# Cross-attention with a mixture of experts: four key blocks projected ahead of the mask, queries stored once per part, the full context loaded last

**Profiler page.** The page is one execution under the profiler, slowest core; times in us unless marked ns, Lnnn a source line. Parts: engine busy times, 40 slices in busy tenths (PEclk is TensorE's granted clock), DMA queues, the critical chain, the costliest instruction groups (busy, mean ns, idle before and its releaser), DMA issues.

```text
span 484.9 us, 13170 instructions
## 1 busy us (share of the span) xinstructions
PE 379.5 (78%) x3471; PEld 199.2 (41%) x3471; DVE 336.8 (69%) x500; ACT 235.7 (49%) x411; POOL 145.3 (30%) x396
## 2 busy tenths in 40 slices
PE   0264530559999999999999999898328999999996
PEld 0154420112323322323232222223226898888886
DVE  5683320979999999999889999512568655564653
ACT  1100250027888888888888878575103323322321
POOL 9991100134454454454445445321000000000000
PEclk9965555559999999999999999889666999999999
DMA  7996185000000000000000000030000011111101
GB/s 224 352 281 219 42 168 109 22 19 10 19 22 23 24 19 18 17 19 23 24 22 22 17 18 17 23 91 1 1 0 0 2 46 44 45 45 45 45 0 43
DMA packets 32671, 26.40 MB, mean 54 GB/s; under 512 B 4262, under 2 KB 30670, under 8 KB 32494
## 3 DMA queue, kind: packets, MB, share of 16 engines
q1 hardware_dynamic: 28845, 22.16, 16.0%
q10 hardware_dynamic: 3616, 3.48, 3.2%
q0 software_dynamic: 160, 0.13, 0.3%
HBM read 21.26 MB, written 4.28 MB: 53 GB/s over the span
## 4 chain that ended last, share of the span: by engine, by line
PE 60%; DVE 20%; issue 8%; DMA 3%; SPq 2%; POOL 2%; ACT 2%; DVEq 1%; POOLq 1%; ACTq 0%
PE PS L848 14%; PE PS L724 11%; PE PS L709 10%; PE PS L859 9%; PE PS L692 9%; DVE tile_max L983 8%; PE PS L648 2%; DMA k_scr<-k_parts 2%; SPq L286 2%; POOL k_max L463 2%; DVE maxT L996 1%; PE PS L625 1%; ACT ctx_all L580 1%; DVE st L898 1%; DVE unit_max L991 1%
## 5 line engine op out<-in xcount | busy, mean ns | idle before, releaser
L983 DVE TENSOR_REDUCE tile_max<-PS 128x1024 f32 x160 | 189.1, 1213 | 34.7 <-PE PS L692 32.0
L580 ACT ACTIVATE ctx_all<-PS 128x512 f32<-128x512 f32 x320 | 179.1, 595 | 47.3 <-PE PS L709 43.3
L709 PE MATMUL PS<-q_st,k_exp 64*128 64x512 bf16 x320 | 108.4, 390 | 4.1 <-ACT ctx_all L580 2.1
L692 PE MATMUL PS<-k_max,q_st 64*128 64x256 bf16 x640 | 80.5, 288 | 36.4 <-POOL k_max L463 27.4
L724 PE MATMUL PS<-ctx_all,v_now 128*9 128x256 f32 x1280 | 100.8, 388 | 2.5 <-DVE tile_max L983 1.7
L848 PE MATMUL PS<-xn_parts,w_parts 128*128 128x512 f32 (+1 forms) x288 | 71.6, 405 | 1.1 <-DVE w_parts L1087 1.1
L709 PEld LDWEIGHTS PS<-q_st,k_exp 64*128 64x128 bf16 x320 | 29.0, 93 | 82.2 <-ACT ctx_all L580 61.1
L610 ACT ACTIVATE k_parts<-PS 128x512 f32<-128x512 f32 (+1 forms) x48 | 28.6, 598 | 70.1 <-PE PS L848 70.1
L848 PEld LDWEIGHTS PS<-xn_parts,w_parts 128*128 128x128 f32 (+1 forms) x288 | 51.9, 184 | 15.7 <-issue 1.2
L692 PEld LDWEIGHTS PS<-k_max,q_st 64*128 64x128 bf16 x640 | 25.9, 96 | 66.9 <-DVE tile_max L983 34.3
L1137 DVE TENSOR_TENSOR q_st<-k_parts,PS 128x512 f32<-128x512 f32 (+1 forms) x48 | 32.5, 685 | 26.6 <-ACT k_parts L610 26.4
(11 more groups left out here) (130 smaller groups left out, 256.8 us busy)
## 6 DMA issues: line engine op xcount, KB each, us to landing
mask_sb<-in_mask SPq DMA_DIRECT2D x6, 1024.0 KB, 13.0
k_ring<-k_scr SPq DMA_DIRECT2D x168, 24.5 KB
ctx_all<-in_ctxT SPq DMA_DIRECT2D x1, 3328.0 KB, 19.4
k_parts<-in_gu SPq DMA_DIRECT2D x8, 352.0 KB, 3.0
q_scr<-k_parts ACTq DMA_DIRECT2D x6, 256.0 KB, 4.0
q_st<-q_scr ACTq DMA_DIRECT2D x4, 384.0 KB, 9.1
k_parts<-in_dn SPq DMA_DIRECT2D x8, 128.0 KB, 2.8
k_scr<-k_parts SPq DMA_DIRECT2D x5, 192.0 KB, 2.8
```

Of the source, the lines that this page charges most:

```text
L580: nc.scalar.activation(prob[:, b, h, :], PS[:, h, :], ACT.Exp).then_inc(exp_done, 1)
L692: last = nc.tensor.matmul(scores, q_st[rows, m, q0:q0 + P], k_max[rows, :], start=True, stop=not masked)
L709: last = nc.tensor.matmul(PS[:, h, :], k_exp[rows, b * KT:(b + 1) * KT], q_st[rows, e, :], start=True, stop=not masked)
L983: nc.vector.tensor_reduce(tile_max[:, s % 2, :, bass.ds(it, 1)].rearrange("p (h i t) a -> p h i (t a)", h=2, i=2) [:, :, i, :], PS[:, SM + ...
```

**Timings so far.**

| what | value |
|---|---|
| time, median of 3 runs (lowest to highest) | 485.75 us (482.02 to 485.96) |
| the profiled execution's own time | 486.6 us |
| its span | 484.9 us |
| mean granted TensorE clock | 0.88 |
| busy: PE, DVE, ACT, POOL | 379.5, 336.8, 235.7, 145.3 us |
| first score matmul of the attention | 82.77 us |

**Reference program.**

```python
x = x + xattn(layernorm(x), ctx, ctx, mask)      # x 1024x128, ctx 6404x128, mask 1024x6404
x = x + ffn(layernorm(x))

def xattn(query, key, value, mask):              # H = 16 heads of HW = 8
    q = einsum('bsd,hwd->bhsw', query, Wq) + bq
    k = einsum('btd,hwd->bhtw', key, Wk) + bk
    v = einsum('btd,hwd->bhtw', value, Wv) + bv
    logits = where(mask, -1e8, einsum('bhsw,bhtw->bhst', q, k))
    attn = einsum('bhst,bhtw->bhsw', softmax(logits), v) / sqrt(HW)
    return einsum('bhsw,ohw->bso', attn, Wo) + bo

def ffn(x):                                      # I = 352, 7 routed experts, top 2, and a shared one
    out = expert(x, sg, su, sd)
    w = top-2 weights of softmax(x @ wr.T + rb)
    for e in range(7):
        out = out + w[..., e:e+1] * expert(x, rg[e], ru[e], rd[e])
    return out
# a masked key is True; the input's mask has the same row for every query: True for all keys below a length
```

**Modification.** The last four blocks (`SURE = 4`) belong to the range whatever the mask is. Their context columns are loaded ahead of the mask into `ctx_sure`, projected at the start of TensorE's program, split, and stored for heads 0 to 3 before the mask is known, for the other heads while unit 0 runs. Only the remaining blocks (`rest`, `dyn`) are projected behind the control words, each from a load of its own columns into `ctx_blk`, in place of a GpSimd copy out of `ctx_all`. In a unit the four blocks now come first. A part of the queries is stored once, in place of once per copy; the copies come from overlapping loads, unit 0 first, the rest behind the loop. The full context, which only a sum needs, is loaded after that, and the sum moves from ScalarE to VectorE, behind the maxima. The zeroing of `q_st` goes, and contractions use 52 rows in place of 64; the ring's upper rows are set as 32-bit words, one half on GpSimd, one on VectorE. Control words are made in fewer operations, and the probabilities lie in `mask_sb` in place of `ctx_all`.

```diff
+SURE = 4
+USED = MAX_ROW + PARTS
...
-        prob = ctx_all[:, 0:2048].rearrange("p (b h q) -> p b h q", b=2, h=2)
+        prob = mask_sb[:, :, :].rearrange("p t k -> p (t k)")[:, 4 * NT * H * (HW + 1):4 * (NT * H * (HW + 1) + 2048)] \
+            .bitcast(F32).rearrange("p (b h q) -> p b h q", b=2, h=2)
+        q_parts = ctx_all[:, 0:PARTS * S // 2].bitcast(BF16).rearrange("p (j q) -> p j q", j=PARTS)
+        ctx_sure = ctx_all[:, PARTS * S // 2:PARTS * S // 2 + SURE * BLK]
...
+        def store_part(sp, j, cols, own, h0, h1, landed):
+            for i in range(PARTS - j):
+                r0 = K_ROW[j] + HW * i
+                sp.dma_start(k_scr[h0:h1, r0:r0 + HW, cols], k_parts[h0 * HW:h1 * HW, j, own]).then_inc(landed, 16)
+
+        def store_keys(sp, cols, own, h0, h1, landed):
+            for j in range(PARTS):
+                store_part(sp, j, cols, own, h0, h1, landed)
+
+        def load_queries(eng, h, units, landed):
...
+                eng.dma_start(q_st[r0:r0 + HW * n, units[0]:units[1], :],
+                              q_scr.rearrange("(p h) r q -> h r p q", h=2)
+                              [h, 0:HW * n, p0:p0 + n_p, c * 512:(c + 1) * 512]).then_inc(landed, 16)
...
+            sp.dma_start(ctx_sure, ctxT[:, TP - SURE * BLK:TP]).then_inc(sure_in, 16)
             for n, (t0, nt) in enumerate(PIECES):
...
-            sp.dma_start(ctx_all[:, :], ctxT).then_inc(ctx_in, 16)
-
+            sp.wait_ge(dve_step, V_KSURE)
+            store_keys(sp, sure_cols, slice(0, SURE * BLK), 0, 4, k_first)
+            sp.wait_ge(act_step, A_QPART)
+            sp.wait_ge(dve_step, V_QPARTS)
+            for i in range(PARTS):
+                sp.dma_start(q_scr[:, HW * i:HW * (i + 1), :], q_parts[:, i, :]) \
+                    .then_inc(q_stored, 16)
+            sp.wait_ge(q_stored, 16 * PARTS)
+            load_queries(sp, 1, (0, 1), q_first)
...
+            load_context(sp.snap(block_of(0, first)))
...
+            sp.wait_ge(mrow_stored, 16)
+            sp.wait_ge(k_first, 16 * COPIES)
+            load_ahead(0, 32)
+
+            with sp.Fori(0, rest) as it:
...
+                sp.wait_ge(k_part0, it + 2)
+                sp.sem_inc(passed_sp, 1)
+                store_part(sp, 0, cols, own, 0, H, k_stored)
...
+            sp.wait_ge(k_stored, rest * (16 * COPIES))
+            sp.sem_inc(passed_sp, 1)
+            load_more(0)
+            store_keys(sp, sure_cols, slice(0, SURE * BLK), 4, H, k_later)
...
+            sp.wait_ge(k_later, 16 * COPIES)
+            load_ahead(1, 64)
+            load_max(0)
+            with sp.Fori(1, UNITS) as s:
+                load_more(s)
+                load_ahead(s + 1, s * 32 + 64)
                 load_max(s)
...
+            const(nc.gpsimd.memset(ring_words[32:HALF, :, :], MINUS_ONES))
...
-                nc.gpsimd.memset(q_st[h * HALF + 32:(h + 1) * HALF, :, :], 0.0).then_inc(q_zeroed, 1)
...
-                nc.gpsimd.memset(k_ring[h * HALF + 32:(h + 1) * HALF, :, :], -1.0).then_inc(ring_set, 1)
...
-                nc.gpsimd.tensor_copy(ctx_blk[:, :], ctx_all[:, bass.ds(blk * BLK, BLK)]).then_inc(ctx_copied, 1)
...
             for h in range(2):
-                for c in range(QC):
-                    act.dma_start(q_st[h * HALF:h * HALF + MASK_ROW, c * NP:(c + 1) * NP, :],
-                                  q_scr.rearrange("(p h) r q -> h r p q", h=2)[h, :, :, c * 512:(c + 1) * 512]) \
-                        .then_inc(q_stacked, 16)
...
-            nc.scalar.activation(ctx_all[:, :], ctx_all[:, :], ACT.Copy, accum_out=csum[:, :]).then_inc(csum_done, 1)
-            act.wait_ge(csum_done, 1)
+                load_queries(act, h, (1, NP), q_rest)
+            for h in range(2):
+                load_queries(act, h, (NP, UNITS), q_rest)
+            act.dma_start(ctx_all[:, :], ctxT).then_inc(ctx_in, 16)
...
+            pe.wait_ge(sure_in, 16)
+            for n in range(2):
+                last = nc.tensor.matmul(PS[:, n, :], wk_sb[:, :], ctx_sure[:, n * 512:(n + 1) * 512],
+                                        start=True, stop=True)
+            last.then_inc(k_mm, 1)
+            for t in range(2 * SURE):
+                last = nc.tensor.matmul(PS[:, 6 + t // 4, t % 4 * D:(t % 4 + 1) * D], ctx_sure[:, t * KT:(t + 1) * KT],
+                                        wv_sb[:, :], start=True, stop=True)
+            last.then_inc(v_mm, 1)
...
+            with pe.Fori(0, dyn) as it:
+                pe.wait_ge(blk_in, it * 16 + 16)
                 pe.wait_ge(k_split, it * 3 + 1)
-                nc.tensor.matmul(PS[:, 0, 0:BLK], wk_sb[:, :], ctx_all[:, bass.ds(blk * BLK, BLK)],
-                                 start=True, stop=True).then_inc(k_mm, 1)
-                pe.wait_ge(ctx_copied, it + 1)
+                nc.tensor.matmul(PS[:, 0, 0:BLK], wk_sb[:, :], ctx_blk[:, :], start=True, stop=True).then_inc(k_mm, 1)
                 pe.wait_ge(v_evac, it + 1)
...
+                    if s == 1:
+                        pe.wait_ge(q_rest, 16 * 4 * PARTS)
+                        pe.wait_ge(k_split, dyn * 3 + 3)
+                        pe.wait_ge(v_evac, dyn + 1)
...
+            nc.vector.memset(ring_words[HALF + 32:P, :, :], MINUS_ONES).then_inc(ring_set, 1)
...
+            dve.wait_ge(ctx_in, 16)
+            nc.vector.tensor_reduce(csum[:, :], ctx_all[:, :], AX, ALU.add).then_inc(csum_done, 1)
```

More of the change, by code:

```diff
@@ L48 @@
 FLOOR = -1.0e9
+MINUS_ONES = -(1.0 + 0xBF80 / 2.0 ** 23)
 LAG = 3
@@ L52 @@
 RING = 32
+SURE = 4
+COPIES = 6
+USED = MAX_ROW + PARTS
 def padded_keys(T):
@@ L148, in xattn_moe @@
         ctl = sb("ctl", [1, 5], I32)
+        slope = sb("slope", [1, 4])
+        shift = sb("shift", [1, 4])
         mrow_bf = sb("mrow_bf", [NT, KT], BF16)
@@ L238, in roles @@
             return m, e_old, e_new
[L240 to L251, removed]
-        def block_of(it, first):
-            return nc.s_assert_within(it + first, 0, NB - 1, skip_runtime_bounds_check_because="it < NB - first")
+        V_SET = 7
+        V_XN1 = V_SET + 8
+        V_KSURE = V_XN1 + 3
+        V_Q1 = V_KSURE + 2
+        V_QPARTS = V_KSURE + 3
+        V_RES = V_QPARTS + 3
+        V_FLAG = V_RES + 3
+        V_MROW = V_FLAG + 1
+        V_CTL = V_MROW + 5
+        V_NORM_A = V_CTL + 8
+        V_MEAN = V_NORM_A + 8
+        V_ATT = V_MEAN + 25
+        V_ATT_T = V_ATT + 1
+        V_XN2 = V_ATT_T + 9
+        V_XN2_T = V_XN2 + 1
+        V_SPLIT = V_XN2_T + 3
+        V_GAP = V_SPLIT + 13
+        A_QPART = 5
+        def block_of(it, first):
+            return nc.s_assert_within(it + first, 0, NB - SURE, skip_runtime_bounds_check_because="it <= NB - SURE - first")
+        def store_part(sp, j, cols, own, h0, h1, landed):
[6 more added lines that the diff above has]
+        def load_queries(eng, h, units, landed):
+            c, p0 = divmod(units[0], NP)
+            n_p = units[1] - units[0]
+            for j in range(PARTS):
+                n = PARTS - j
+                r0 = h * HALF + K_ROW[j]
+                eng.dma_start(q_st[r0:r0 + HW * n, units[0]:units[1], :],
+                              q_scr.rearrange("(p h) r q -> h r p q", h=2)
+                              [h, 0:HW * n, p0:p0 + n_p, c * 512:(c + 1) * 512]).then_inc(landed, 16)
         block = ctx.enter_context(nc.Block())
@@ L276, in _, with load_context, load_block @@
             first = sp.value_load(ctl[0:1, 0:1], min_val=0, max_val=NB - MIN_BLK)
[L277 to L292, removed]
+            nblk = sp.value_load(ctl[0:1, 1:2], min_val=MIN_BLK, max_val=NB)
+            rest = sp.value_load(ctl[0:1, 3:4], min_val=MIN_BLK - AHEAD, max_val=NB - AHEAD)
             k_src = k_scr.rearrange("(p h) r k -> h r p k", h=2)
-            def load_block(unit, it, landed, before):
+            def load_context(blk):
+                sp.dma_start(ctx_blk[:, :], ctxT[:, bass.ds(blk * BLK, BLK)]).then_inc(blk_in, 16)
+            def load_block(unit, it, blk, landed, seen):
                 p = sp.snap(unit & (NP - 1))
-                blk = sp.snap(block_of(it, first))
                 g = sp.snap(nblk * unit + it)
@@ L305, in load_block, with load_ahead, load_more @@
                                  k_src[h, :, bass.ds(p, 1), bass.ds(blk * BLK, BLK)]).then_inc(landed, 16)
+            def load_ahead(unit, seen):
+                for n in range(AHEAD):
+                    load_block(unit, n, NB - SURE + n, k_in[n], seen)
+            def load_more(s):
+                with sp.Fori(0, rest) as it:
+                    load_block(s, it + AHEAD, sp.snap(block_of(it, first)), k_more, (rest * s + it) * 32 + 32)
             def load_max(unit):
@@ L316, in _ @@
                 sp.sem_inc(k_in[n], 32)
[L317 to L322, removed]
+            sp.wait_ge(consts, N_CONST)
+            sp.wait_ge(ring_set, 1)
+            sp.wait_ge(mrow_stored, 16)
+            sp.wait_ge(k_first, 16 * COPIES)
+            load_ahead(0, 32)
+            with sp.Fori(0, rest) as it:
```

(102 more changed lines are left out.)

161 lines of the change are left out of this document (74 added, 87 removed).

**Forecast.** The prediction took a serial chain ahead of the attention, not arithmetic, as the bound where the change acts. It summed 485.8 - 26 (chain) - 1.5 (control words) + 2 (stall) to about 460 us, 452 to 469 in 8 of 10 cases.

**Effect.** The kernel now needs 2.4% less time.

The changed kernel takes 473.74 us (median of 4, 472.47 to 475.65) beside 485.4 us for the kernel before (now the median of 4 runs): a ratio of 0.9755, 95% interval 0.9724 to 0.9786. That is 11.7 us, 45% of the 25.8 us that were forecast. The profiled execution spans 470.8 us, where the one before spans 484.9 us, 14.1 us more.

What follows compares the result with a forecast made beforehand.

Steps and rivals of the forecast that it cites:

- what goes from the chain ahead of the scores: Between control words and first score matmul: 8 us in place of 34, so 26 us less.
- control words 1.5 us earlier: Ahead of the projection: control words ready 1.5 us sooner, without the full context competing, despite 0.5 MB more before the mask.
- the stretches that should not change: Attention's steady stretch, 217 us at a clock of 0.98, keeps the same work; the context sum falls into VectorE's idle end.
- I count 2 us of stall: First unit: second unit's loads and first unit's maxima queue behind the other heads' stores, giving back 2 us.
- The way to a slower kernel: Steady stretch: over 0.36 us lost per block by low clock or late ring loads, 490 us or more; slower: 0.03.

**Why the prediction was wrong.**

**The main cause of the measured 11.7 us.** The change does bring the first score matmul 29.1 us forward (82.77 to 53.66 us), and gives 15.7 us of that back before the first exponentials, which come only 13.4 us sooner (103.36 to 89.96 us). Of the 14.1 us between the two profiled executions, 13.4 lie ahead of that point; the medians are 11.7 us apart, and the 2.4 us between the two figures are spread between executions (482.0 to 486.0 us for the kernel before). In unit 0 TensorE waits 14.6 us for its fifth key block and 5.1 us for unit 1's first one. What it waits for is the transfers that the change moved into that unit: the full context in one piece of 3.3 MB, the remaining queries, and the key stores of the other heads. With the context sent in 13 pieces over later units, the key stores put ahead of the control words and half the queries sent later, and the rest of the change left as it is, the kernel took 458.22 us: 15.5 us come back, about as much as had been given back. The way from the first scores to the first exponentials shows it by steps: 20.6 us in the kernel before, 36.3 in the changed one, 25.2 with the context in unit 5 and the key stores early, 21.7 with half the queries later as well, and 21.0 with the context in pieces too.

**Right: what goes from the chain ahead of the scores.** The prediction counted 34 us between control words and first scores, of which 8 would stay, and control words 1.5 us earlier. Measured: 44.95 us for the control words in place of 48.74 (3.8 us earlier), and 8.7 us from there to the scores. So 25.3 us for the 26 that were forecast, and 3.8 for 1.5: together 27.5 us forecast, 29.1 measured.

**Right: the stretches that should not change.** From the first exponentials to the end of the last unit's maxima it is 207.3 us before and 206.3 us after. The sum over the context on VectorE takes 7.1 us and falls into idle time: from the end of the maxima to the experts' first matmul it is 58.5 us before (310.7 to 369.2) and 58.6 us after (296.3 to 354.9).

**Wrong: "I count 2 us of stall".** The step that failed is the term of the sum for what is given back. The prediction listed the transfers and named one mechanism, the second unit's loads and the first unit's maxima queueing behind the other heads' stores; but it gave 2 us to a stall that cost 15.7. The wait that it named measured 5.1 us. The larger one, 14.6 us for unit 0's own fifth block beside the context and the queries, it did not name. It counted ring loads at 1.8 us, and did not ask what a ring load takes beside a bulk transfer. In the changed kernel the fifth block's ring load took over 10 us and its stores 6.7 us. The profile before had a warning: its last key store took 10.24 us to land, from 69.00 us, while the queries came in beside it (ScalarE's issue of them, and KB and median us to landing of each):

```profile
65.50 2.25 ACTq L563 DMA_DIRECT2D q_st<-q_scr  x4
```

```profile
q_st<-q_scr ACTq DMA_DIRECT2D x4, 384.0 KB, 9.1
```

The sum read those 10.24 us as a cost that the change removes. More likely they were contention, which the change moves along with the queries and adds the context to: with half the queries sent later, the fifth block's stores landed 2.85 us after the last issue in place of 7.25. In the kernel before itself this was not tried.

**What each transfer cost, by taking it away.** With the context's load put into unit 5 alone, the fifth block came at 68.7 us in place of 76.6 (a wait of 6.2 us in place of 14.6) and the first exponentials 5.3 us sooner; the time stayed at 473.50 us, since the one transfer then made the way from there to the end of the maxima 7.2 us longer (a ring load of 10.7 us, a wait of 5.7 us and 7 us at a mean clock of 0.60). With the context in 13 pieces over units 1 to 13 and nothing else moved, 466.51 us. With the key stores put ahead of the control words alone, 471.48 us, and the fifth block as late as before, at 75.9 us. Context and stores together, 11.4 us sooner at the first exponentials, more than the 5.3 and 3.3 us of each alone, because either alone leaves the other's wait: with only the context away TensorE waits 7.7 us for unit 1's first block behind the stores, and with only the stores away 14.4 us for the fifth block beside the context. With half the queries later as well, the fifth block's stores landed in 2.85 us in place of 7.25, and the wait for that block was 2.5 us.

**The way to a slower kernel.** The prediction's rival was a loss in the steady stretch by the low clock or by late ring loads, 0.36 us in each of 75 blocks (27 us in all, which would end at 487 us rather than the 490 it gave). It does not happen in the changed kernel. It is a real mechanism, though: the context put into unit 5 made that stretch 7.2 us longer, by one late ring load and the lower clock behind it.

**What stays open.** The context in pieces differs from the whole in three ways: 256 KB in place of 3.3 MB, 2 KB in place of 26 KB in one run per partition, and one piece in each of 13 units in place of all bytes at once. No run tells which of them spares the ring loads; pieces sent one right behind the other, or in unit 0, were not tried. The Trainium skill's page "DMA: Bandwidth & Descriptors", section "Queues, rings and completion order", says that SyncE's and ScalarE's transfers use the same 16 engines, each of which takes turns between its queues packet by packet. The traces agree in that a small load issued by SyncE goes from 1.6 us to over 10 us beside ScalarE's bulk transfer; how the engines took turns no trace here shows.

**What to carry to other kernels.**

A load that nobody needs soon is not free because it is issued late: beside small loads that the chain waits for, a bulk transfer costs what it delays them by, and moving it only moves the cost. Send it in pieces spread over the time that is there: here one of 256 KB in each unit, each landing in 2.8 us, where a ring load was issued 5.9 us ahead of its need. And price every DMA on the chain with the traffic that will run beside it, not with its time alone. When a change moves work out of a serial chain, list the transfers that now meet in the freed time, and compare their landing times in the profile before.

**What the runs showed of the hardware.**

- A ring load of two times 24.5 KB took 1.6 us with no bulk transfer beside it, and over 10 us (10.7 us in unit 5) beside a transfer of 3.3 MB from another engine's queue. With pieces of 256 KB, one in each unit, TensorE waited at most 0.4 us at a time for the ring's blocks (both runs, 100 to 290 us).
- After the wait in unit 5 (5.7 us in one piece) TensorE's mean granted clock was 0.60 from 171 to 178 us, so mostly the lower of its two levels, and 1.00 again from 178 us.
- Some of VectorE's operations stood still beside GpSimd's fills. In the kernel before two operations on 128x8 elements took 5.0 and 3.2 us, and ended as GpSimd's two memsets of `q_st` did (4.75 to 18.64 us); the same operations take 0.17 us in the changed kernel, where no such fill runs beside them. A cast of 128x1024 took 6.1 us and ended at 35.8 us, 0.5 us behind the second memset of `k_ring`; such a cast takes 0.69 us in the changed kernel. Groups of the kernel before and of the changed kernel:

```profile
L898 DVE TENSOR_SCALAR st<-st 128x8 f32<-128x8 f32 x1 | 5.0, 5006 | 0.0
```

```profile
L979 DVE TENSOR_SCALAR st<-st 128x8 f32<-128x8 f32 x1 | 0.2, 172 | 0.0
```

  The Trainium skill's page "SBUF — State Buffer", section "Who interferes with whom", says that VectorE and GpSimd share a pair of ports, that VectorE's `tensor_scalar` can need it, and that the engine that comes second waits for the other's whole instruction; both traces agree. It probably cost the kernel before little: TensorE still stood idle for 6.7 us among the mask's column sums that follow. This was not tried.
- The mask's column sums ended 3.0 us sooner (43.5 to 40.5 us), though 0.5 MB more came in ahead of the mask; the full context, issued at 20.77 us in the kernel before, no longer came in beside it. TensorE's idle time among them that the profile puts down to "issue" went from 6.7 to 2.8 us. The cause was not tried.
